# A PE loop whose four value matmuls are issued two and two, with a score job between them

## The chip, the cores and the metric

The kernel runs on one NeuronCore of a Trainium2 chip. The metric is the device time of one launch, in microseconds. The engines are TensorE (PE, its weight loads shown apart as PEld), VectorE (DVE), ScalarE (ACT), GpSimd (POOL) and the sync engine (SP), which issues the DMAs. Each engine works through its own list of instructions in order, and they wait for one another by semaphores.

## The reference

Two parts follow each other for x of shape 8 x 1024 x 256 (batches, tokens, width): a gated attention with 16 heads of width 16, and a two-layer local attention with feed-forward. The change lies in the first. Cut to what matters there:

```python
h = _layernorm(x) * (1 + ca) + sa
inner, outer, v = heads(h @ Wi), heads(h @ Wo), heads(h @ Wv)        # b, 16 heads, 1024, 16
alignment = einsum('bhqd,bhkd->bhqk', inner, outer) / sqrt(16)
attn = softmax(alignment) * aperture[query] * expression[key]
attn = attn / (attn.sum(-1, keepdims=True) + 1e-08)
converged = einsum('bhqk,bhkd->bhqd', attn, v)
x = x + ga * (rotate(converged) @ Wout)
x = x + gb * two_layers_of_local_attention_and_feed_forward(norm(x))
```

## The kernel before

The attention part is an outer loop over the 8 batches and, within a batch, over 64 steps e. The 16 heads go in 4 groups of 4 heads (G), the queries in 2 halves of 512; a group with a half is a unit u (8 of them), and the keys go in 8 blocks of 128 (kc). So e = 8 u + kc.

For each unit two things are computed. **Score jobs** (`score_job`, line 583): queries on partitions, 512 keys in a row, written to one of two PSUM banks, from which DVE takes the row maximum (`maximum`, line 1071). There are 32 jobs for a unit, 256 in a batch; 44 run ahead of step 0 and then four in a step, so that they are used up after step 52. A job may start when DVE has taken the maximum of the job two before it. **Transposed scores** (`st`, line 603): keys on partitions, 512 queries in a row, with the maximum subtracted through three more rows of the operand. A step has two pairs of heads of them; ACT takes the exponential of each pair (line 865) into `pr`. `st` works one step ahead: in step e PE computes the scores of step e + 1.

**Value matmuls** (`pv`, line 613): for each of the 4 heads a stationary operand of 128 keys x 32 columns (16 values, the sum, the gated sum, zeros) and the 512 columns of `pr`, all in fp32. Head h writes partitions 32 h to 32 h + 31 of one PSUM bank, added up over the 8 key blocks. Each fp32 matmul leaves two records in the trace. At the end of a unit ACT copies the bank, PE transposes it back (`result`, line 621, in the third step of the next unit) and DVE normalises it (one step later). In the sixth step of a unit PE transposes the maxima of the next unit (`maxima`, line 592), after five small DVE operations.

Near the end of a batch DVE takes the statistics for the next one (steps 38 to 42), and from step 53 PE transposes and projects the next batch's input in the places where the jobs stood.

PE's order within a step is written out by hand, in the loop `for k in range(4)`: at k = 0 and 1 a pair of transposed scores, at k = 3 the value matmuls, and at each k a job behind that. No scheduler changes it.

Of the kernel before, what the change touches and what calls it, by code (L numbers as in the profile page):

```python
# [27 lines left out]
NT = T // P  # L28
# [5 lines left out]
G = 4  # L34
NG = H // G
# [4 lines left out]
NU = NG * NH  # L40
# [26 lines left out]
def build(nc, x, Wa, ba, We, be, Wi, Wo, Wv, Wout, Wout_sw, head_vec, sgn, wqkv, q_scale, k_scale,  # L67
# [7 lines left out]
    with ctx:  # L75
        def sem(name):
            return ctx.enter_context(nc.semaphore(name))
# [71 lines left out]
        with ExitStack() as scope:  # L149
# [8 lines left out]
                u=tmp(f"u_s{s}", [P, D]),  # L158
# [13 lines left out]
                st=tmp(f"st_s{s}", [P, 2, 6]),  # L172
# [49 lines left out]
        s_vg = sem("s_vg")  # L222
        s_st_ps = sem("s_st_ps")
        s_exp = sem("s_exp")
        s_pv = sem("s_pv")
# [293 lines left out]
        def _(pe):  # L519
# [3 lines left out]
            for n in range(3):  # L523
                for k in range(DC):
                    mm = pe.matmul(psum[0:B, n, :], cT[:, k, :], wmod_sb[:, k, n * HALF:(n + 1) * HALF],
                                   start=(k == 0), stop=(k == DC - 1))
# [5 lines left out]
            def hT_group(b, c, prev):  # L532

                k, hf = c // 2, c % 2
                if c == 0:
                    pe.wait_ge(s_hn, b * 2 + 2)
                if c >= 2:
                    pe.wait_ge(s_hT, b * 4 + c - 1)
                elif prev:
                    pe.wait_ge(s_max, b * (NU * MU) + (c - 1))  # L540
                for t in range(4):
                    mm = pe.transpose(psum[:, 6 + c % 2, t * P:(t + 1) * P], hn[:, 4 * hf + t, k * P:(k + 1) * P], ident[:])
                mm.then_inc(s_hT_ps, 1)

            def project(b, n, k):

                qk, m, h = n // 4, (n // 2) % 2, n % 2
                if n == 0 and k == 0:
                    pe.wait_ge(s_hT, b * 4 + 4)
                if n >= 2 and k == 0:  # L550
                    pe.wait_ge(s_part, b * (4 * BLOCKS) + (4 * (n - 2) + 2))
                mm = pe.matmul(psum[:, 6 + n % 2, :], wi_sb[:, qk, k, m * P:(m + 1) * P],  # L552
                               hT[:, k, h * HALF:(h + 1) * HALF], start=(k == 0), stop=(k == DC - 1))
                if k == DC - 1:
                    mm.then_inc(s_proj, 1)

            def v_tile(b, t, prev):

                if t == 0 and prev:
                    pe.wait_ge(s_exp, b * (NU * 16))  # L560
                if t >= 4:
                    pe.wait_ge(s_v, b * NT + t - 3)
                    pe.wait_ge(s_z, b * NT + t - 3)
                for k in range(DC):
                    mm = pe.matmul(psum[:, t % 4, 0:D + NEA], hT[:, k, t * P:(t + 1) * P], wvea[:, k, :],
                                   start=(k == 0), stop=(k == DC - 1))
                mm.then_inc(s_v_ps, 1)

            def v_done(b):
                pe.wait_ge(s_v, b * NT + NT)  # L570
                pe.wait_ge(s_z, b * NT + NT)

            def score_job(b, q):

                u, m, kh = q // MU, (q % MU) // NH, q % NH
                g, h, a = u // 2, m // (NT // NH), m % (NT // NH)
                if q % (2 * MU) == 0:
                    pe.wait_ge(s_stack_in[g % 2], b * (STACK_IN * 2) + STACK_IN * (g // 2 + 1))
                if q >= 2:
                    pe.wait_ge(s_max, b * (NU * MU) + (q - 1))  # L580
                else:
                    pe.wait_ge(s_part, b * (4 * BLOCKS) + (4 * (6 + q) + 2))
                pe.matmul(psum[:, 6 + kh, :], stack[0:KS, g % 2, 0, u % 2, h, a * P:(a + 1) * P],  # L583
                          stack[0:KS, g % 2, 1, kh, h, :], start=True, stop=True).then_inc(s_s_ps, 1)

            def maxima(b, u):

                pe.wait_ge(s_msplit, b * (NU * 5) + (u * 5 + 5))
                if u > 1:
                    pe.wait_ge(s_conv, b * NU + u - 1)  # L590
                pe.nop(nofuse=True)
                pe.transpose(bank_bf16(4 + u % 2)[0:PART * TU, 0:P], m3[:].rearrange("p a m -> p (a m)"), identb[:]) \
                    .then_inc(s_mT_ps, 1)

            def st(b, e, pair):

                u, kc = e // NT, e % NT
                if kc == 0 and pair == 0:
                    pe.wait_ge(s_m_in[u % 2], FREE + b * (48 * NG) + 48 * (u // 2 + 1))
                if 2 * e + pair >= 2:  # L600
                    pe.wait_ge(s_exp, b * (NU * 16) + (2 * e + pair - 1))
                for h in (2 * pair, 2 * pair + 1):
                    mm = pe.matmul(psum[:, h, :], stack[0:KS + PART, (u // 2) % 2, 1, kc // 4, h, (kc % 4) * P:(kc % 4 + 1) * P],  # L603
                                   stack[0:KS + PART, (u // 2) % 2, 0, u % 2, h, :], start=True, stop=True)
                mm.then_inc(s_st_ps, 1)

            def pv(b, e):
                u, kc = e // NT, e % NT
                pe.wait_ge(s_exp, b * (NU * 16) + (2 * e + 2))
                if kc == 0:  # L610
                    pe.wait_ge(s_vg, b * (NG * 2) + (u // 2 * 2 + 2))
                for h in range(G):
                    mm = pe.matmul(psum[h * VW:(h + 1) * VW, 4 + u % 2, :], vg[:, (u // 2) % 2, kc, h, :],  # L613
                                   pr[:, e % 2, h, :], start=(kc == 0), stop=(kc == NT - 1))
                mm.then_inc(s_pv, 1)

            def result(b, u):

                pe.wait_ge(s_osb, b * NU + u + 1)
                for t in range(NT // NH):  # L620
                    mm = pe.transpose(psum[:, 4 + u % 2, t * P:(t + 1) * P], o_sb[:, t * P:(t + 1) * P], ident[:])
                mm.then_inc(s_oT_ps, 1)

            def cv_group(b, c):

                hf, k = c // 2, c % 2
                if c == 0:
                    pe.wait_ge(s_conv, b * NU + NU)
                for t in range(4):
                    mm = pe.transpose(psum[:, CV_BANKS[c], t * P:(t + 1) * P], cv[:, 4 * hf + t, k * P:(k + 1) * P], ident[:])  # L630
                mm.then_inc(s_cvT_ps, 1)
# [25 lines left out]
            def batch(b, more):  # L657
                for e in range(NU * NT):
                    u, kc = e // NT, e % NT
                    jobs = range(min(AHEAD + 4 * e, NU * MU), min(AHEAD + 4 * e + 4, NU * MU))  # L660
                    ahead = e - NEXT
                    for k in range(4):
                        if k < 2 and e + 1 < NU * NT:
                            st(b, e + 1, k)
                        if k == 3:
                            pv(b, e)
                        if k < len(jobs):
                            score_job(b, jobs[k])
                        if k < 2 and more and 0 <= ahead < 2:
                            hT_group(b + 1, 2 * ahead + k, True)  # L670
                        if k < 2 and more and 2 <= ahead < 2 + BLOCKS:
                            project(b + 1, ahead - 2, k)
                        if k == 1 and kc == 2 and u > 0:
                            result(b, u - 1)
                        if k == 1 and kc == 5 and u + 1 < NU:
                            maxima(b, u + 1)
                if more:
                    for t in range(2):
                        v_tile(b + 1, t, True)
                result(b, NU - 1)  # L680
                if more:
                    for t in range(2, NT):
                        v_tile(b + 1, t, True)
                for c in range(2):
                    cv_group(b, c)
                if more:
                    v_done(b + 1)
                else:
                    pe.wait_ge(s_exp, b * (NU * 16) + NU * 16)
                for c in range(2, 4):  # L690
                    cv_group(b, c)
                if more:
                    start(b + 1, last=b)
                else:
                    for t in range(NT):
                        out_tile(b, t)
# [10 lines left out]
            with pe.Fori(0, B - 1) as b:  # L707
                batch(b, True)
            batch(B - 1, False)

            def w2_block(w, l, n):
# [913 lines left out]
```

## Time and profile before

| | |
|---|---|
| time, median of 3 runs | 5736.5 us (5735.0 to 5745.5) |
| the profiled execution | 5745.5 us, its span 5743.6 us |
| PE busy | 5265.5 us, 92% of the span |
| DVE busy | 4255.0 us, 74% |
| ACT busy | 2725.2 us, 47% |
| GpSimd busy | 1022.7 us, 18% |
| mean granted clock of PE | 0.967 of full speed |

The span runs from the first instruction of the profiled execution to its last; its own time is 1.9 us longer. A busy time is the time in which at least one instruction of that engine was under way, so that matmuls that overlap are not counted twice: the sum of the durations of a group can be far above its busy time.

### The profile page before, as it was taken

How to read it: one execution, taken by the hardware profiler on the slowest of the kernel's cores; microseconds unless marked ns; L12 is line 12 of the kernel's file. 1: busy time of each engine (PE TensorE's matmuls, PEld its weight loads, DVE VectorE, ACT ScalarE, POOL GpSimd, SP SyncE). 2: the span in 40 equal slices, each digit the busy share in tenths (PEclk: the TensorE clock that was granted, in tenths of full speed). 3: DMA queues.
4: the chain of work that ended last, by engine and by line, in shares of the span. 5: the costliest groups of instructions: out<-in, count | busy, mean ns of one | idle time of the engine just before them, and what ended most of it. 6: DMA issues, size and time to landing. Idle time of an engine off the chain costs nothing.

```text
span 5743.6 us, 93748 instructions
## 1 busy us (share of the span) xinstructions
PE 5265.5 (92%) x29772; PEld 3081.9 (54%) x29772; DVE 4255.0 (74%) x11183; ACT 2725.2 (47%) x5409; POOL 1022.7 (18%) x1341
## 2 busy tenths in 40 slices
PE   4989898989898988899999999999999999999998
PEld 1232323232323232577777777776777776777776
DVE  5878686878687876677777777777777777777776
ACT  0535353535353545444444444454454454444544
POOL 1010100101010100222222222222222222222221
PEclk7989898999898999999999999999999999999999
DMA  4332322232323130000000000000000000000000
GB/s 106 94 60 34 60 34 60 33 60 33 60 34 67 35 62 16 33 7 9 8 7 26 13 7 9 8 7 26 12 7 10 6 7 27 11 6 10 6 8 6
DMA packets 163936, 161.02 MB, mean 28 GB/s; under 512 B 26100, under 2 KB 155976, under 8 KB 163408
## 3 DMA queue, kind: packets, MB, share of 16 engines
q1 hardware_dynamic: 163536, 156.42, 13.1%
q8 instruction: 162, 2.65, 0.2%
q14 instruction: 238, 1.95, 0.1%
HBM read 111.48 MB, written 44.09 MB: 27 GB/s over the span
## 4 chain that ended last, share of the span: by engine, by line
PE 68%; DVE 19%; issue 6%; DMA 2%; SPq 2%; POOL 1%; ACT 1%; DVEq 0%; POOLq 0%; ACTq 0%
PE psum L811 13%; PE psum L743 9%; PE psum L613 8%; DVE mx L1071 8%; PE psum L583 7%; PE psum L718 6%; PE psum L782 4%; PE psum L791 4%; PE psum L603 4%; PE psum L774 3%; PE psum L766 3%; PE psum L755 2%; DVE big_s L1267 2%; PE psum L552 2%; DMA stack<-parts_d 1%
## 5 line engine op out<-in xcount | busy, mean ns | idle before, releaser
L1071 DVE TENSOR_REDUCE mx<-psum 128x1 f32<-128x512 f32 x2048 | 1323.2, 686 | 338.9 <-PE psum L583 334.6
L865 ACT ACTIVATE pr<-psum 128x1024 f32<-128x1024 f32 x1024 | 1000.2, 1021 | 1061.3 <-PE psum L603 1061.2
L583 PE MATMUL psum<-stack 96*128 96x512 bf16 x2048 | 833.7, 413 | 187.4 <-DVE mx L1071 89.7
L906 ACT ACTIVATE big_s<-big_s,mxl_s 128x256 f32<-128x256 f32 x1024 | 507.5, 496 | 656.1 <-DVE mxl_s L1275 656.1
L811 PE MATMUL psum<-hlT_s,w_sb 128*128 128x128 f32 (+1 forms) x6144 | 786.9, 281 | 24.3 <-DVE hlT_s L1312 21.9
L811 PEld LDWEIGHTS psum<-hlT_s,w_sb 128*128 128x128 f32 (+1 forms) x6144 | 693.0, 180 | 158.2 <-ACT hlT_s L921 55.3
L743 PE MATMUL psum<-wqkv_sb,uT_s 128*128 128x512 f32 x1536 | 748.7, 610 | 1.0 <-DVE uT_s L1228 1.0
L583 PEld LDWEIGHTS psum<-stack 96*128 96x128 bf16 x2048 | 198.8, 97 | 979.4 <-DVE mx L1071 866.4
L603 PE MATMUL psum<-stack 99*128 99x512 bf16 x2048 | 628.3, 390 | 19.8 <-issue 18.3
L613 PE MATMUL psum<-pr,vg 128*32 128x512 f32 x4096 | 549.4, 610 | 0.4 <-ACT pr L865 0.4
L766 PE MATMUL psum<-kT_s,qz_s 128*128 128x256 f32 x2048 | 517.9, 391 | 0.0
L1267 DVE CUSTOM_DVE_ANT_0 big_s<-psum,mask_s,rn_s 128x256 f32<-128x256 f32 x1024 | 437.3, 476 | 11.4 <-PE psum L766 5.9
L766 PEld LDWEIGHTS psum<-kT_s,qz_s 128*128 128x128 f32 x2048 | 368.1, 192 | 112.5 <-ACT qz_s L898 48.8
L1520 POOL TENSOR_TENSOR rn_s<-ss_s,neghalf 128x8 f32<-128x8 f32 x256 | 419.8, 1655 | 19.0
L888 ACT ACTIVATE pT_s<-psum 128x1024 f32<-128x1024 f32 x128 | 131.1, 1024 | 568.2 <-PE psum L743 566.7
L718 PE MATMUL psum<-w_sb,pT_s 128*128 128x256 f32 (+1 forms) x1536 | 390.2, 396 | 6.5 <-issue 4.7
L743 PEld LDWEIGHTS psum<-wqkv_sb,uT_s 128*128 128x128 f32 x1536 | 265.5, 192 | 230.5 <-issue 198.7
L603 PEld LDWEIGHTS psum<-stack 99*128 99x128 bf16 x2048 | 197.1, 100 | 278.5 <-issue 75.7
L1282 DVE TENSOR_SCALAR big_s<-big_s,rz_s 128x256 f32<-128x256 f32 x1024 | 315.5, 351 | 18.3
L718 PEld LDWEIGHTS psum<-w_sb,pT_s 128*128 128x128 f32 (+1 forms) x1536 | 271.0, 189 | 100.8 <-issue 59.1
L1323 DVE SCALAR_TENSOR_TENSOR pT_s<-psum,b_sb,pT_s 128x128 f32<-128x128 f32 (+1 forms) x768 | 209.2, 342 | 123.2 <-ACT pT_s L929 115.3
L929 ACT ACTIVATE pT_s<-psum,b_sb 128x128 f32<-128x128 f32 (+1 forms) x768 | 216.5, 367 | 167.9 <-PE psum L811 167.2
(166 smaller groups left out, 6534.4 us busy)
## 6 DMA issues: line engine op xcount, KB each, us to landing
stack<-parts_d SPq DMA_DIRECT2D x384, 128.0 KB, 6.4
parts_d<-parts SPq DMA_DIRECT2D x64, 384.0 KB, 2.5
hn<-in_x SPq DMA_DIRECT2D x8, 1024.0 KB, 9.2
xr<-in_x SPq DMA_DIRECT2D x8, 1024.0 KB, 5.7
x_d<-xr SPq DMA_DIRECT2D x8, 1024.0 KB, 4.4
tab<-tab_d SPq DMA_DIRECT2D x32, 256.0 KB, 2.6
mask_s<-in_mask SPq DMA_DIRECT2D x64, 128.0 KB, 2.3
out_x<-o_s SPq DMA_DIRECT2D x64, 128.0 KB, 1.7
```

Of the source, the lines that this page charges most:

```text
L583: pe.matmul(psum[:, 6 + kh, :], stack[0:KS, g % 2, 0, u % 2, h, a * P:(a + 1) * P], stack[0:KS, g % 2, 1, kh, h, :], start=True, stop=True ...
L603: mm = pe.matmul(psum[:, h, :], stack[0:KS + PART, (u // 2) % 2, 1, kc // 4, h, (kc % 4) * P:(kc % 4 + 1) * P], stack[0:KS + PART, (u // 2 ...
L613: mm = pe.matmul(psum[h * VW:(h + 1) * VW, 4 + u % 2, :], vg[:, (u // 2) % 2, kc, h, :], pr[:, e % 2, h, :], start=(kc == 0), stop=(kc == ...
L718: mm = pe.matmul(psum[:, bk, 0:D], hid[0:rows, cc, :], w2_sb[0:rows, l, cc, :], start=(cc == 0), stop=(cc == FC - 1))
L743: mm = pe.matmul(psum[:, bk + m, :], w["uT"][:, l, k * (P + 1):k * (P + 1) + P], wqkv_sb[:, l, k, m * INNER:(m + 1) * INNER], start=(k == ...
L766: mm = pe.matmul(psum[:, bk + h // 2, (h % 2) * 2 * P:(h % 2 + 1) * 2 * P], w["qz"][:, h, :], w["kT"][:, l, h // 2, :], start=True, stop=True)
L811: mm = pe.matmul(psum[0:rows, bk + 1 + m // 4, (m % 4) * P:(m % 4 + 1) * P], w1_sb[:, l, k, col:col + rows], w["hlT"][:, k, :], start=(k = ...
L865: act.activation(pr[:, e % 2, 2 * pair:2 * pair + 2, :], psum[:, 2 * pair:2 * pair + 2, :], ACT.Exp, scale=DH ** -0.5).then_inc(s_exp, 1)
L906: ins = act.activation(w["big"][:, h, :], w["big"][:, h, :], ACT.Exp, bias=w["mx"][:, h:h + 1], accum_out=w["z"][:, h:h + 1])
L1071: dve.tensor_reduce(mx[:, u % 2, m, kh:kh + 1], psum[:, 6 + kh, :], AX.X, ALU.max).then_inc(s_max, 1)
L1267: ins = dve.tensor_tensor_reduce(out=w["big"][:, h, :], in0=psum[:, bk + h // 2, (h % 2) * 2 * P:(h % 2 + 1) * 2 * P], in1=w["mask"][:], s ...
L1520: gp.tensor_tensor(w["rn"][:, half_h], w["ss"][:, half_h], neghalf[:, 0:LH], ALU.pow).then_inc(w["s_rn"], 1)
```

## The change

`pv` gets a third argument, the pair of heads. It is called twice in a step, at k = 2 for heads 0 and 1 and at k = 3 for heads 2 and 3. The waits stand ahead of pair 0, the semaphore is raised behind pair 1.

```diff
-            def pv(b, e):
+            def pv(b, e, pair):
                 u, kc = e // NT, e % NT
-                pe.wait_ge(s_exp, b * (NU * 16) + (2 * e + 2))
-                if kc == 0:
-                    pe.wait_ge(s_vg, b * (NG * 2) + (u // 2 * 2 + 2))
-                for h in range(G):
+                if pair == 0:
+                    pe.wait_ge(s_exp, b * (NU * 16) + (2 * e + 2))
+                    if kc == 0:
+                        pe.wait_ge(s_vg, b * (NG * 2) + (u // 2 * 2 + 2))
+                for h in (2 * pair, 2 * pair + 1):
                     mm = pe.matmul(psum[h * VW:(h + 1) * VW, 4 + u % 2, :], vg[:, (u // 2) % 2, kc, h, :],
                                    pr[:, e % 2, h, :], start=(kc == 0), stop=(kc == NT - 1))
-                mm.then_inc(s_pv, 1)
+                if pair == 1:
+                    mm.then_inc(s_pv, 1)
...
                     for k in range(4):
-                        if k < 2 and e + 1 < NU * NT:
-                            st(b, e + 1, k)
-                        if k == 3:
-                            pv(b, e)
+                        if k < 2:
+                            if e + 1 < NU * NT:
+                                st(b, e + 1, k)
+                        else:
+                            pv(b, e, k - 2)
                         if k < len(jobs):
                             score_job(b, jobs[k])
```

PE's order in a common step of the loop, before: L603 are the transposed scores, L583 the score jobs, L613 the value matmuls, L580 and L601 register work for the waits.

```order
L601 REGISTER_ALU
L603 MATMUL psum<-stack 128x512 x2
L580 REGISTER_ALU
L583 MATMUL psum<-stack 128x512
L601 REGISTER_ALU
L603 MATMUL psum<-stack 128x512 x2
L580 REGISTER_ALU
L583 MATMUL psum<-stack 128x512
L580 REGISTER_ALU
L583 MATMUL psum<-stack 128x512
L613 MATMUL psum<-pr,vg 32x512 x4
L580 REGISTER_ALU
```

The same step in the changed kernel, where the value matmuls are L614:

```order
L601 REGISTER_ALU
L603 MATMUL psum<-stack 128x512 x2
L580 REGISTER_ALU
L583 MATMUL psum<-stack 128x512
L601 REGISTER_ALU
L603 MATMUL psum<-stack 128x512 x2
L580 REGISTER_ALU
L583 MATMUL psum<-stack 128x512
L614 MATMUL psum<-pr,vg 32x512 x2
L580 REGISTER_ALU
L583 MATMUL psum<-stack 128x512
L614 MATMUL psum<-pr,vg 32x512 x2
```

Two of the four moved ahead of the third job; the last job of the step still comes behind all four.

From step 53 on there are no jobs. PE's order there before (L592 is the transpose of the maxima, L542 that of the next batch's input, L588 register work):

```order
L603 MATMUL psum<-stack 128x512 x2
L542 MATMUL psum<-ident,hn 128x128 x4
L588 REGISTER_ALU
L592 MATMUL psum<-identb,m 48x128
L613 MATMUL psum<-pr,vg 32x512 x4
L601 REGISTER_ALU
```

And in the changed kernel:

```order
L603 MATMUL psum<-stack 128x512 x2
L542 MATMUL psum<-ident,hn 128x128 x4
L588 REGISTER_ALU
L592 MATMUL psum<-identb,m 48x128
L614 MATMUL psum<-pr,vg 32x512 x4
L601 REGISTER_ALU
```

The four stand together, as they did before. The order of DVE, ACT, GpSimd and SP is the same in both kernels.

## Rows read from the trace of the kernel before

**Rows 1.** The page's first part: busy time, share of the span, instructions

```profile
PE 5265.5 (92%) x29772; PEld 3081.9 (54%) x29772; DVE 4255.0 (74%) x11183; ACT 2725.2 (47%) x5409; POOL 1022.7 (18%) x1341
```

**Rows 2.** The page's second part: PE's granted clock in tenths, 40 slices

```profile
PEclk7989898999898999999999999999999999999999
```

**Rows 3.** The page's fifth part, value matmuls: busy us, mean ns of one | idle before

```profile
L613 PE MATMUL psum<-pr,vg 128*32 128x512 f32 x4096 | 549.4, 610 | 0.4 <-ACT pr L865 0.4
```

**Rows 4.** Timeline, a common step: start us, us, engine, line, count, [idle before]

```profile
1030.64 0.39 PE L583 MATMUL psum<-stack 96*128 96x512 bf16 x1
...
1031.07 2.59 DVE L1071 TENSOR_REDUCE mx<-psum 128x1 f32<-128x512 f32 x4 [0.56 <-PE psum L583]
...
1031.96 0.90 PE L583 MATMUL psum<-stack 96*128 96x512 bf16 x2
1032.79 1.06 PE L613 MATMUL psum<-pr,vg 128*32 128x512 f32 x8
1033.79 0.39 PE L583 MATMUL psum<-stack 96*128 96x512 bf16 x1
```

**Rows 5.** Chain of waits through the step before: start us, us, what

```profile
1028.58 0.70 DVE mx L1071
...
1029.33 0.39 PE psum L583
1029.72 0.99 PE psum L613 x8
```

**Rows 6.** Timeline of PE, step 54: a full-width fp32 matmul of 512 columns

```profile
1167.88 1.02 PE L552 MATMUL psum<-hT,wi_sb 128*128 128x512 f32 x2
```

**Rows 7.** Two-wide matmuls of the layers, and full-width ones of 128 columns

```profile
L782 PE MATMUL psum<-pT_s,v_s x4096: 272/273/476, 2339.4 to 5718.4; 128*64 128x128 f32 x196
...
3005.06 2.13 PE L782 MATMUL psum<-pT_s,v_s 128*64 128x128 f32 x32
...
1162.67 0.60 PE L542 MATMUL psum<-ident,hn 128*128 128x128 f32 x4
```

**Rows 8.** Timeline of PE, step 50, which holds a result (L621)

```profile
1151.24 0.39 PE L583 MATMUL psum<-stack 96*128 96x512 bf16 x1
...
1152.55 0.38 PE L583 MATMUL psum<-stack 96*128 96x512 bf16 x1
1152.77 0.60 PE L621 MATMUL psum<-ident,o_sb 128*128 128x128 f32 x4
1153.20 0.38 PE L583 MATMUL psum<-stack 96*128 96x512 bf16 x1
1153.52 1.06 PE L613 MATMUL psum<-pr,vg 128*32 128x512 f32 x8
1154.51 0.39 PE L583 MATMUL psum<-stack 96*128 96x512 bf16 x1
```

**Rows 9.** Timeline of PE, maxima transposed in step 13 and in step 53

```profile
1023.35 0.39 PE L583 MATMUL psum<-stack 96*128 96x512 bf16 x1
...
1025.66 0.22 PE L592 MATMUL psum<-identb,m 128*48 128x128 bf16 x1 [0.62 <-DVE m L1087]
...
1027.50 0.39 PE L583 MATMUL psum<-stack 96*128 96x512 bf16 x1
...
1163.45 0.22 PE L592 MATMUL psum<-identb,m 128*48 128x128 bf16 x1 [0.17 <-DVE m L1087]
1163.59 1.06 PE L613 MATMUL psum<-pr,vg 128*32 128x512 f32 x8
```

**Rows 10.** Timeline of PE: value matmuls of steps 51 and 52

```profile
1156.66 1.07 PE L613 MATMUL psum<-pr,vg 128*32 128x512 f32 x8
...
1160.14 1.06 PE L613 MATMUL psum<-pr,vg 128*32 128x512 f32 x8
```

**Rows 11.** Timeline of PE: value matmuls of steps 41 and 42

```profile
1120.79 1.07 PE L613 MATMUL psum<-pr,vg 128*32 128x512 f32 x8
...
1124.53 1.06 PE L613 MATMUL psum<-pr,vg 128*32 128x512 f32 x8
```

## The prediction

> **What bounds the kernel now.** I read the page's first two parts, then one step of the attention loop as a timeline, then the chain of waits through it, and last the steps that differ from the common one. The page puts PE at 92% of the span, DVE at 74% and ACT at 47% [rows 1], and the second part shows PE's granted clock at nine tenths or more in most slices [rows 2]. So PE is the first suspect, but what counts is how the changed stretch runs. That stretch is the step loop of the attention part, in the first 2.3 ms: 8 batches of 64 steps, as the 4096 records of the value matmuls say (4 heads, 2 passes of each fp32 matmul, 512 steps) [rows 3].
>
> A common step, from one score job behind the value matmuls to the next, lasts 1033.79 − 1030.64 = 3.15 us [rows 4]. In it DVE takes four maxima, 2.59 us in a row, after 0.56 us of idle time. PE issues transposed scores and score jobs until the second and third job (the "x2" at 1031.96), then the value matmuls at 1032.79 and the next job 1.00 us after that. The chain through a step goes from a maximum on DVE (0.70) to a score job (0.39) and the value matmuls (0.99) [rows 5], and from there over the next job, the transposed scores and one more job back to DVE. So neither engine is full: the loop is closed through both. The eight records of the value matmuls, 0.61 us each, are busy for only 1.06 us together [rows 4, 3]: the four heads run beside one another, in two passes.
>
> **The change part by part.** No instruction is added. In steps 0 to 52 of each batch, the ones that still have score jobs, PE now issues two heads, a job, the other two heads, a job, in place of a job, four heads, a job. In steps 53 to 63 nothing stands between the halves, so PE's stream is what it was; I cost them at nothing. The wait for the exponentials moves one job forward with the first half. It costs nothing: the scores from which ACT makes them stand a whole step ahead in PE's order, and ACT is busy for 47% of the time [rows 1]. DVE, ACT, GpSimd and the DMA queues keep their order.
>
> *What does a half cost?* No row shows two of these heads alone, so I bound it. Below: half of the four, 0.5 us, if array time went by heads. Above: four passes one behind the other. The two passes of a full-width fp32 matmul of 512 columns are busy for 1.02 us [rows 6]; less one record of 0.61 that leaves 0.41 a pass, and 1.6 us for four. Nearest rows: the two passes of four heads are busy for 1.06 us, only 4% longer than those of one full-width matmul, so a pass does not get cheaper by being narrower. Two-wide matmuls exist in the later layers: 32 records of 128x64 weights, 0.273 us each, fill 2.13 us, that is (2.13 − 0.27) / 15 = 0.124 us for each wave of two, against (0.60 − 0.27) / 3 = 0.11 us for full-width ones of the same 128 columns [rows 7]. So a wave of two costs a whole pass too, between 1.0 and 1.13 of it. I take a half at what the whole costs: 0.99 us until the next job can start (1153.52 to 1154.51), and 0.32 us from a job to a half behind it (1153.20 to 1153.52), where a job that follows a job's like takes 0.22 (1152.55 has its follower at 1152.77) [rows 8]. The extra 0.10 us in front and what the 0.99 holds beyond two passes of 0.45 come with the change between full width and narrow, and are now paid twice.
>
> The Trainium skill speaks of this in "TensorE: Matmul & The Clock Gate", Part 3, the table of measured speedups: three column tiles of 512 columns gain 2.38 times, four row tiles 3.07 times. Taken as a rule, a group costs more the wider it is (1.26 and 1.30 single matmuls), so two heads would be cheaper than four, by an estimate from that page some 0.1 us a half, or 85 us in the whole kernel less than I forecast. The trace does not bear it out for the four heads, which together take 4% longer than one full-width matmul; it is a rival below with a small chance.
>
> *A common step.* After the change PE waits for no one: job 1 is at +1.32 (1031.96 − 1030.64), the first half at +1.64, job 2 at +2.63, the second half at +2.95, the next job at +3.94. Job 2 needs the maximum of job 0, which DVE has at about +1.7; the next job needs that of job 1, at about +2.4 (from +0.43, 0.65 each) [rows 4]. Both are early. So 3.94 against 3.15, +0.79 us. What was hidden before is 0.5 us of PE time in the wait for DVE; what goes in there is a half of 1.3 us.
>
> *A step that gives back a result* (6 in a batch, four transposes behind job 1): the transposes stand at +1.53 and the next matmul could start at +1.96 (1153.20 − 1151.24) [rows 8]. So the first half comes at +2.06 and the step takes 2.06 + 0.99 + 0.32 + 0.99 = 4.36 against 3.27, +1.09 us.
>
> *A step with the transposed maxima* (6): the matmul waits for DVE's five small operations and starts at +2.31 (1025.66 − 1023.35) [rows 9]. The value matmuls can follow 0.14 us behind it (1163.45, 1163.59) [rows 9]. 2.31 + 0.14 + 0.99 + 0.32 + 0.99 = 4.75 against 4.15 (to 1027.50), +0.60.
>
> *The step after DVE's normalisation* (6): before 1160.14 − 1156.66 = 3.48 [rows 10], since DVE's extra work pushed out the jobs. Now DVE has 3.94 − 2.59 = 1.35 us free, so 3.94, +0.46.
>
> *Steps with statistics for the next batch* (5 in each batch but the last): before 1124.53 − 1120.79 = 3.74 [rows 11]. DVE's surplus over a common step fits under 1.35 us. Four of them go to 3.94, +0.20; the one in these rows also holds a result, 4.36, +0.62.
>
> The sum for a batch of 53 changed steps: 31 × 0.79 + 4 × 0.20 + 5 × 1.09 + 0.62 + 6 × 0.46 + 6 × 0.60 = 24.49 + 0.80 + 5.45 + 0.62 + 2.76 + 3.60 = 37.7 us. Seven of these, and the last batch without statistics, 35 × 0.79 + 6 × (1.09 + 0.46 + 0.60) = 40.6 us: 264.0 + 40.6 = 305 us. The work between batches and the layers behind them keep their order and are costed at nothing; a DMA load that lands in the loop gets more time, not less. The profiled execution took 5745.5 us (span 5743.6 and 1.9 around it), so its successor would take 6050; the median of the runs shown is 9 us lower, which gives 6041.
>
> **The rivals.**
> *Faster: a half costs half.* Then the next job comes 0.54 us behind a half (0.99 less one pass of 0.45). A common step is 1.32 + 0.32 + 0.54 + 0.32 + 0.54 = 3.04, −0.11; a result step 3.46, +0.19; a maxima step 3.85, −0.30; the others about −0.1 or nothing. About −4.6 us a batch, −37 in all: some 5700 us. For it: PE does idle in the step and DVE is idle for 0.56 us of 3.15 [rows 4]. Against it: rows 6 and 7. It decides from a half under 0.6 us, where a common step stays at 3.15.
> *No change.* A half at just that 0.6 us; nothing in the rows points there.
> *Slower, but less: narrow groups are cheaper than wide ones,* by 0.1 us a half: 424 steps × 0.2 us = 85 us less, 5956 us.
> *Slower, and more: the halves fall apart where they adjoin.* In steps 53 to 63 the four heads run in two passes only if PE goes on taking the heads of both halves beside one another. If it takes two and two, each of these steps gets two more passes, 0.82 us, in 7 batches and 11 steps: +63 us, 6104. Against it: PE sees the same matmuls in the same order there, and no wait between them.
> *The change does not reach the chip's order.* PE's stream does have the halves apart in 424 steps, so I give this nothing.
>
> **How the numbers follow.** The forecast has 0.85, narrow groups cheaper 0.06, halves falling apart 0.04, a half for half 0.04, no change 0.01. Within the forecast, passes of two between 0.41 and 1.13 × 0.41 = 0.46, where I use 0.45, give over four passes in 424 steps −68 to +17 us; the lower end is the less likely, since it leaves nothing of what a pass of four costs beyond a single one. The clock adds some 15 us either way: each dip in it now meets a PE without idle time, and fewer idle stretches may leave fewer dips. I take 5985 to 6085, which leaves most of the rivals out. Faster by over 0.2% (about what a measurement of this kernel can tell from no change) 0.04, within it 0.01, slower 0.95.
>
> **What would show each step right or wrong.** Of the changed kernel: value matmuls in groups of four records that are busy for about 1.05 us each, not 0.6; job to half 0.32 us and half to job 0.99; a common step of 3.94 us with DVE idle for about 1.3 us in two gaps, and PE's busy share in the loop near 100%; DVE's 2.59 us of maxima no longer in one piece; result steps 4.36, maxima steps 4.75; steps 53 to 63 as before, and the layers too. PE's busy time on the value matmuls would rise from 549 us [rows 3] by 424 × 1.06 to about 1000 us. I am wrong if four records are busy for clearly less than 1 us, or if the steps keep near 3.15.

## The result, and the profile after

The changed kernel takes 6024.9 us (median of 4 runs, 6024.6 to 6032.8) where the kernel before takes 5741.0 (median of 4): a ratio of 1.0499, 95% interval 1.0484 to 1.0514. It is 284 us slower; 305 us slower was forecast. The 6041 us forecast lay only 16 us too high, and not 21, because the median of the kernel before is 5741.0 us here and was 5736.5 when the forecast was made.

The page of the changed kernel, its first and second part, its groups of maxima and of value matmuls:

```profile
span 6027.8 us, 93748 instructions
...
PE 5630.7 (93%) x29772; PEld 3135.8 (52%) x29772; DVE 4292.4 (71%) x11183; ACT 2725.3 (45%) x5409; POOL 1024.0 (17%) x1341
...
PEclk7999999999999999989999999999999999999999
...
L1074 DVE TENSOR_REDUCE mx<-psum 128x1 f32<-128x512 f32 x2048 | 1358.3, 689 | 583.5 <-PE psum L583 577.8
...
L614 PE MATMUL psum<-pr,vg 128*32 128x512 f32 x4096 | 989.6, 607 | 0.4 <-ACT pr L868 0.4
```

and the group of maxima on the page of the kernel before:

```profile
L1071 DVE TENSOR_REDUCE mx<-psum 128x1 f32<-128x512 f32 x2048 | 1323.2, 686 | 338.9 <-PE psum L583 334.6
```

The number of instructions is the same, and one record of the value matmuls is as long as before (607 against 610 ns). But the time in which at least one of them runs went from 549.4 [rows 3] to 989.6 us. Fewer of them run side by side. PE's wait for the exponentials ahead of them is 0.4 us in all, as before. DVE's idle time ahead of its maxima grew from 338.9 to 583.5 us: it waits more for PE.

The chain of waits through a common step of the changed kernel (start us, us, what), to be held against [rows 5]:

```profile
1095.78 0.98 PE psum L614 x4
1096.76 0.32 PE psum L583
1097.09 0.98 PE psum L614 x4
1098.07 0.32 PE psum L583
1098.39 0.43 PE psum L603 x2
1098.82 0.22 PE psum L583
1099.04 0.43 PE psum L603 x2
1099.48 0.22 PE psum L583
1099.69 0.98 PE psum L614 x4
```

From 1095.78 to 1099.69 the chain holds PE alone: 3.91 us, a step, without one wait for DVE. Before, a maximum of 0.70 us stood in each turn of the loop. The two pieces of 0.98 us are the two halves. Each is as long as the whole group was (0.99 in [rows 5]), with four records in it instead of eight.

The timeline of the changed kernel, the rows of PE and DVE that matter in a common step:

```profile
1098.00 0.39 PE L583 MATMUL psum<-stack 96*128 96x512 bf16 x1
...
1098.43 2.00 DVE L1074 TENSOR_REDUCE mx<-psum 128x1 f32<-128x512 f32 x3 [0.61 <-PE psum L583]
...
1099.31 0.38 PE L583 MATMUL psum<-stack 96*128 96x512 bf16 x1
1099.62 1.05 PE L614 MATMUL psum<-pr,vg 128*32 128x512 f32 x4
1100.61 0.39 PE L583 MATMUL psum<-stack 96*128 96x512 bf16 x1
1100.93 1.05 PE L614 MATMUL psum<-pr,vg 128*32 128x512 f32 x4
1101.04 0.69 DVE L1074 TENSOR_REDUCE mx<-psum 128x1 f32<-128x512 f32 x1 [0.61 <-PE psum L583]
1101.91 0.39 PE L583 MATMUL psum<-stack 96*128 96x512 bf16 x1
```

DVE's four maxima are no longer in one piece as in [rows 4]: three run, DVE waits 0.61 us for the job behind the first half, takes one, and waits 0.61 us again.

### The profile page after: what moved, and what is told of

Its sections match the earlier page's. It is cut to its first block, busy times and chain, and to the rows that moved or that the text cites. A ratio compares the mean times of both kernels' runs of the same rounds, so it can differ in the third digit from the quotient of the medians.

```text
span 6027.8 us, 93748 instructions
## 1 busy us (share of the span) xinstructions
PE 5630.7 (93%) x29772; PEld 3135.8 (52%) x29772; DVE 4292.4 (71%) x11183; ACT 2725.3 (45%) x5409; POOL 1024.0 (17%) x1341
## 4 chain that ended last, share of the span: by engine, by line
PE 77%; DVE 13%; issue 5%; DMA 2%; SPq 1%; POOL 1%; ACT 1%; DVEq 0%; POOLq 0%; ACTq 0%
PE psum L614 15%; PE psum L814 12%; PE psum L746 9%; PE psum L583 8%; PE psum L603 7%; PE psum L721 5%; PE psum L785 4%; PE psum L794 4%; PE psum L777 3%; PE psum L769 3%; DVE mx L1074 3%; PE psum L758 2%; DVE big_s L1270 2%; PE psum L552 2%; DMA stack<-parts_d 1%
## 5 line engine op out<-in xcount | busy, mean ns | idle before, releaser
L1074 DVE TENSOR_REDUCE mx<-psum 128x1 f32<-128x512 f32 x2048 | 1358.3, 689 | 583.5 <-PE psum L583 577.8
L614 PE MATMUL psum<-pr,vg 128*32 128x512 f32 x4096 | 989.6, 607 | 0.4 <-ACT pr L868 0.4
L583 PE MATMUL psum<-stack 96*128 96x512 bf16 x2048 | 823.9, 406 | 106.4 <-DMA stack<-parts_d 54.4
L583 PEld LDWEIGHTS psum<-stack 96*128 96x128 bf16 x2048 | 198.0, 97 | 1085.2 <-DVE mx L1074 930.0
L603 PE MATMUL psum<-stack 99*128 99x512 bf16 x2048 | 623.2, 387 | 19.8 <-issue 18.5
L603 PEld LDWEIGHTS psum<-stack 99*128 99x128 bf16 x2048 | 196.2, 99 | 283.0 <-issue 70.5
L1485 POOL TENSOR_TENSOR vg<-hn,zt 128x512 f32<-128x512 f32 x32 | 33.9, 1058 | 1627.4 <-PE psum L614 1118.4
```

The source lines that it names most:

```text
L1074: dve.tensor_reduce(mx[:, u % 2, m, kh:kh + 1], psum[:, 6 + kh, :], AX.X, ALU.max).then_inc(s_max, 1)
```

## The experiments

Theory A is the one of the prediction: a group of value matmuls costs its two passes and the change of width, however many heads stand side by side in it, so the split doubled the cost. The rivals: B, the time goes by heads; C, moving matmuls ahead of the third job starves DVE; D, narrow groups are cheaper; E, only the change of width costs and not the columns; F, the loop is still closed through DVE.

### Two heads left out of the group

```diff
-                for h in range(G):
+                for h in range(G if kc in (0, NT - 1) else 2):
```

> The kernel before, but in six of every eight steps (key blocks 1 to 6) only heads 0 and 1 get their value matmul; those of heads 2 and 3 are left out there, the first and last block keep all four. Theory A (a group costs its two passes however many heads stand side by side): a group of two heads takes as long as one of four, about 1.05 us busy and 0.99 us to the next job, the common step stays at 3.15 us and the time at that of before, within 10 us. Rival B (time goes by heads): the group takes half as long, some 0.5 us less in 48 of 64 steps, so up to 190 us less than before.

Measured: 5737.8 us, ratio 0.9995 (0.9986 to 1.0004). The timeline of PE:

```profile
1033.46 1.05 PE L613 MATMUL psum<-pr,vg 128*32 128x512 f32 x4
1034.45 0.39 PE L583 MATMUL psum<-stack 96*128 96x512 bf16 x1
```

Half of the value matmuls are gone from six steps in eight, and no time with them. The group of four records is busy for 1.05 us and the next job comes 0.99 us behind its start, as behind all four heads [rows 8]. In this kernel one could object that DVE's wait covers a saving. But the 0.99 us is not ended by a wait: the maximum that this job needs was through at 1033.74, 0.7 us before the job started. Rival B is out.

### One head and three

```diff
-                for h in (2 * pair, 2 * pair + 1):
+                for h in ((0,), (1, 2, 3))[pair]:
```

> The changed kernel with the four heads split 1 and 3 instead of 2 and 2. Theory A: both groups take two passes, 1.05 us busy each, the common step is 3.91 us as in the changed kernel, and the time is 6025 us within 8. Rival B (by heads): the first group would be busy for clearly less than the second. Rival D (a group gets dearer with its width, by some 0.1 us from two to four heads): the three would show more than the one, by 0.05 us or so.

Measured: 6026.7 us, ratio 1.0494 (1.0478 to 1.0510), the same as the changed kernel. PE's timeline:

```profile
1096.45 1.04 PE L614 MATMUL psum<-pr,vg 128*32 128x512 f32 x2
1097.43 0.39 PE L583 MATMUL psum<-stack 96*128 96x512 bf16 x1
1097.75 1.06 PE L614 MATMUL psum<-pr,vg 128*32 128x512 f32 x6
1098.74 0.39 PE L583 MATMUL psum<-stack 96*128 96x512 bf16 x1
```

One head is busy for 1.04 us and three for 1.06. With the two of e1 at 1.05 and the four at 1.06 [rows 4] that is the whole price of width: 0.02 us over three more heads. Rival D is out as well. The Trainium skill, "TensorE: Matmul & The Clock Gate", Part 3, puts the span of a packed group at one matmul plus about 4 ns for each further tile. The trace shows (1.06 − 1.04) / 3 = 7 ns for each further head, somewhat more than that and as small beside a group of 1.05 us. The speedups from the same part, read as the prediction read them, give an estimate of 1.30 single matmuls for four; here four take 1.06 / 1.04 = 1.02 of one.

### All four heads, one job earlier

```diff
-                        if k == 3:
+                        if k == 2:
                             pv(b, e)
```

> The kernel before with all four heads in one group, but one job earlier, ahead of the third job instead of the fourth: the move without the split. Theory A: only the second group costs, so the time stays near before. By the loop job 2, two maxima on DVE, job 1, value matmuls, job 2 (0.43 + 1.30 + 0.23 + 0.32 + 0.99) a common step is 3.27 instead of 3.15 us, and the whole 20 to 80 us slower than before. Rival C (what costs is the value matmuls getting ahead of the third job, which starves DVE): most of the 284 us come back, 200 or more.

Measured: 5723.5 us, ratio 0.9967 (0.9955 to 0.9979), 20 us faster, where 20 to 80 us slower was expected by theory A and 200 or more by rival C. So rival C is out, and my estimate of the step was too high. The timeline:

```profile
1030.60 1.06 PE L613 MATMUL psum<-pr,vg 128*32 128x512 f32 x8
1031.60 0.60 PE L583 MATMUL psum<-stack 96*128 96x512 bf16 x2
1032.03 2.52 DVE L1071 TENSOR_REDUCE mx<-psum 128x1 f32<-128x512 f32 x4 [0.63 <-PE psum L583]
...
1033.44 0.38 PE L583 MATMUL psum<-stack 96*128 96x512 bf16 x1
```

From group to group a common step takes 3.15 us, as before. From job 2 at 1031.60 the two maxima are through at 1032.03 + 2 × 0.63 = 1033.29, job 1 starts at 1033.44 and the next group 0.31 us after that, 3.15 in all; I had put 1.30 and 0.23 where 1.26 and 0.15 stand. By the starts of the transposed scores in both traces, result steps take 3.58 instead of 3.28 us, and the five steps with statistics 3.14 to 3.40 instead of 3.62 to 3.74. There, as I read it, the statistics sit on DVE ahead of the maximum of job 0, for which the group no longer has to wait; I had not looked at those steps. Over all batches the steps with statistics give 16 us and the other result steps take 13 back. All 64 steps together are 9 us shorter, and of these some 5 are a fall of the clock that this trace lacks (below). The other 14 of the 23 us between the two spans lie between batches and in the layers, which the edit does not touch. So the runs do not show that the move by itself makes the kernel 20 us faster, only that it does not cost.

### Four heads, split by columns

```diff
+                        split = len(jobs) == 4 and kc in (1, 2, 3, 4, 5, 6)
+                        if k == 2 and split:
+                            pv(b, e, 0, HALF // 2)
                         if k == 3:
-                            pv(b, e)
+                            pv(b, e, HALF // 2 if split else 0, HALF)
```

The last two arguments are the query columns that the group works on.

> The kernel before, but in key blocks 1 to 6 of the steps that have jobs the value matmuls are split by query columns: all four heads on columns 0 to 255, a job, all four heads on columns 256 to 511. The extra change between narrow and full width stays, the extra passes go, since each pass has half the columns. Theory A: each group is followed by the next job 0.54 us after its start; a common split step is 3.04 us (PE without a wait) instead of 3.15, a maxima step 3.85 instead of 4.15, a result step 3.46 instead of 3.27; in all 20 to 40 us faster than before. Rival E (the change between narrow and full width is what costs, not the passes): a group costs about 0.99 whatever its columns, the split steps take 3.9 us and the whole is some 200 us slower.

Measured: 5721.7 us, ratio 0.9964 (0.9951 to 0.9978), 21 us less than before, where theory A had 20 to 40. The timeline:

```profile
1030.36 0.60 PE L623 MATMUL psum<-ident,o_sb 128*128 128x128 f32 x4
1030.89 0.64 PE L614 MATMUL psum<-pr,vg 128*32 128x256 f32 x8
1031.46 0.39 PE L583 MATMUL psum<-stack 96*128 96x512 bf16 x1
1031.78 0.64 PE L614 MATMUL psum<-pr,vg 128*32 128x256 f32 x8
1031.89 0.69 DVE L1076 TENSOR_REDUCE mx<-psum 128x1 f32<-128x512 f32 x1 [0.64 <-PE psum L583]
1032.35 0.39 PE L583 MATMUL psum<-stack 96*128 96x512 bf16 x1
```

This kernel makes as many changes of width as the changed one in these steps. It has more records, 8 in each half, and is faster than before. A half is busy for 0.64 us, with the next job 0.57 us behind its start, against 1.05 and 0.98 for two heads over all columns; 0.54 was expected. Rival E is out: columns are what costs. The two sizes also part the price: 256 columns more take 0.99 − 0.57 = 0.42 us in two passes, so 512 columns take 0.84 us, and 0.15 us of the 0.99 is fixed; with the 0.10 us more in front of a narrow group (0.32 where a job behind a job has 0.22) that is 0.25 us a group that does not go by columns. It is an estimate from two sizes.

The value matmuls differ from the score jobs in two things, in width and in type (fp32 beside bf16). A row of the kernel before, in step 54, parts the two:

```profile
1167.44 0.61 PE L603 MATMUL psum<-stack 99*128 99x512 bf16 x2
1167.88 1.02 PE L552 MATMUL psum<-hT,wi_sb 128*128 128x512 f32 x2
1168.74 0.60 PE L603 MATMUL psum<-stack 99*128 99x512 bf16 x2
```

A full-width fp32 matmul of 512 columns among bf16 ones starts (1167.88 − 1167.44) / 2 = 0.22 us behind the one ahead of it, and the next starts 0.86 us behind it, two passes of 0.43. Neither the 0.10 us in front nor the 0.13 to 0.15 behind is there. So the fixed price comes with the narrow groups and not with fp32.

By the starts of the transposed scores, as for e3, the common split step takes 3.08 us, not 3.04, maxima steps 3.92 instead of 4.15, result steps 3.52 instead of 3.28. Of the 23 us that steps 0 to 52 are shorter in the two traces, some 7 are the fall of the clock that this trace lacks too.

### Cheaper maxima, after the change and before

```diff
-                dve.tensor_reduce(mx[:, u % 2, m, kh:kh + 1], psum[:, 6 + kh, :], AX.X, ALU.max).then_inc(s_max, 1)
+                dve.tensor_reduce(mx[:, u % 2, m, kh:kh + 1], psum[:, 6 + kh, 0:HALF // 2], AX.X, ALU.max).then_inc(s_max, 1)
```

> The changed kernel, but DVE takes each maximum over only the first 256 of the 512 scores (the other half is left out of the maximum), so a maximum costs DVE about 0.42 instead of 0.69 us. Theory A (after the change PE is the bound in the step loop and waits for nobody): a common step stays at 3.91 us; only the maxima steps, where PE waits for DVE, gain 0.3 us each, so 10 to 20 us less than the changed kernel, about 6010 us. Rival F (the loop is still closed through DVE, and the split lengthened that loop): the common step falls as it does in the kernel before, and 100 us or more come off.

> The kernel before with the same cut maxima (half of the scores left out of each). Its common step is closed through a maximum on DVE, so it should fall from 3.15 to PE's own 2.85 us, with maxima steps and steps with statistics falling as well: 100 to 150 us less than before, about 5620 us. By rival F the gain would be the same as in e5.

Measured: after, 5953.3 us, ratio 1.0362 (1.0346 to 1.0378), 72 us less than the changed kernel, where 10 to 20 were expected; before, 5538.1 us, ratio 0.9641 (0.9627 to 0.9656), 208 us less, where 100 to 150 were expected. Both totals were missed, while the common steps came out nearly as expected. A common step of each, first the changed kernel with the cut maxima:

```profile
1206.26 1.05 PE L614 MATMUL psum<-pr,vg 128*32 128x512 f32 x4
...
1210.17 1.05 PE L614 MATMUL psum<-pr,vg 128*32 128x512 f32 x4
```

and the kernel before with them:

```profile
1207.34 0.39 PE L583 MATMUL psum<-stack 96*128 96x512 bf16 x1
...
1208.65 0.64 PE L583 MATMUL psum<-stack 96*128 96x512 bf16 x2
1209.22 1.07 PE L613 MATMUL psum<-pr,vg 128*32 128x512 f32 x8
1210.21 0.39 PE L583 MATMUL psum<-stack 96*128 96x512 bf16 x1
```

The first is 1210.17 − 1206.26 = 3.91 us, as with full maxima: PE waits for nothing there, and rival F is out. The second is 1210.21 − 1207.34 = 2.87 us instead of 3.15. Summed over steps 0 to 52 in both traces, the cut takes 6 us off the changed kernel's loop and 132 us off the other's. What both expectations left out is the work between batches, where 44 jobs run ahead: there the cut took 57 and 66 us. Two things changed in these stretches, and no run parts them: a maximum that a job waits for is shorter, and the mean granted clock rose from 0.82 to 0.90 in the changed kernel and from 0.79 to 0.90 in the one before. Step 0 itself got longer in both, from 5.7 to 6.5 us and from 4.8 to 5.1.

The pair also shows what the wait for DVE had hidden. PE's own common step before the change is at most 2.87 us (a little wait is left in it: the two jobs at 1208.65 start 0.64 − 0.39 = 0.25 us apart, where 0.22 is usual). So about 0.28 us of each 3.15 was a wait; the split put 3.91 − 2.87 = 1.04 us more on PE, and 0.76 of it could not hide.

### A version faster than both

```diff
+                        split = len(jobs) == 4 and kc in (1, 3, 4, 5, 6)
+                        early = e in (39, 40, 42)
+                        if k == 2 and split:
+                            pv(b, e, 0, HALF // 2)
-                        if k == 3:
-                            pv(b, e)
+                        if k == (2 if early else 3):
+                            pv(b, e, HALF // 2 if split else 0, HALF)
```

> The split by columns of e4, but not in result steps (key block 2), where it cost 0.25 us each, and with the undivided group one job earlier in steps 39, 40 and 42 of each batch, where that took 0.3 to 0.6 us off the steps with statistics. By the step tables of e3 and e4: five result steps back at 3.28 (-1.2 us a batch), steps 39, 40 and 42 at 3.4, 3.15 and 3.4 (-1.1 us), in all 15 to 20 us below e4, about 5705 us, 0.6% below the kernel before. Rival: the step behind an early group gives the gain back, and the time stays at e4's.

Measured: 5696.0 us (5 runs), ratio 0.9918 (0.9904 to 0.9932), 26 us below e4, where 15 to 20 were expected, and 50 below the kernel before in the same comparison. Steps 0 to 52 are together 17 us shorter than e4's in the two profiled executions, as expected; most of the rest lies between batches, where the edit changes nothing, and its cause was not tested. The rival was partly right: the step behind step 42 took 0.4 us more than in e4.

## Why the prediction was right, and where it was off

*The mechanism.* A half costs the whole: 0.99 us to the next job was taken and 0.98 measured, 1.05 us busy as forecast, 0.32 us from a job to a half behind it. e1 shows it apart from the change, and e2 for other widths. PE became the only engine in the chain, and DVE is idle in two gaps of 0.61 us, 1.2 us a step where 1.3 was said.

*The common step.* 3.94 was predicted, 3.91 measured. The first half starts 0.31 us behind job 1 (1099.31, 1099.62), not 0.32, and each half takes 0.98. Two parts of the working were off without moving this sum. The prediction says that 0.5 us of PE time was hidden in the wait for DVE and that a half of 1.3 us goes in; e6 shows a wait of about 0.28 us and 1.04 us added, since a half also takes the place of one 0.22 us from job to job. And it takes a pass at 0.45 us, where e4 gives 0.42, with more of the 0.99 fixed.

*Result and maxima steps.* Predicted 4.36 and 4.75. The timeline of the changed kernel, steps with a result (L623) and, in an earlier stretch, with transposed maxima (L592):

```profile
1101.91 0.39 PE L583 MATMUL psum<-stack 96*128 96x512 bf16 x1
...
1104.32 0.22 PE L592 MATMUL psum<-identb,m 128*48 128x128 bf16 x1 [0.72 <-DVE m L1090]
1104.47 1.05 PE L614 MATMUL psum<-pr,vg 128*32 128x512 f32 x4
...
1106.76 0.39 PE L583 MATMUL psum<-stack 96*128 96x512 bf16 x1
...
1285.88 0.39 PE L583 MATMUL psum<-stack 96*128 96x512 bf16 x1
...
1287.41 0.60 PE L623 MATMUL psum<-ident,o_sb 128*128 128x128 f32 x4
1287.94 1.05 PE L614 MATMUL psum<-pr,vg 128*32 128x512 f32 x4
...
1290.23 0.39 PE L583 MATMUL psum<-stack 96*128 96x512 bf16 x1
```

The result step is 1290.23 − 1285.88 = 4.35 us. The maxima step in these rows is 1106.76 − 1101.91 = 4.85, the first of its batch, which was 4.25 before; the next four take 4.74. The sixth, step 45, takes 5.38 in the batches with statistics, and 4.76 before where the clock did not fall: its length was missed by 0.6 us in both kernels, its gain was not. The half follows the transpose of the maxima by 0.15 us, for which 0.14 was read from step 53. The step after the normalisation and those with statistics are at 3.91, which is +0.43 and +0.17 us; in the prediction +0.46 and +0.20.

*Steps 53 to 63.* Costed at nothing, and they took nothing: most take 3.69 us in both traces, and their sum is the same. In step 53 of the changed kernel, at 1300.52, all eight records stand in one group of 1.07 us. So the heads of adjoining halves do run side by side, and the rival of the halves falling apart is out.

*Where the 21 us too many came from.* Three terms. The steps were each sized up to 0.03 us too high, which makes some 7 us over 424 steps. The clock was left at "15 us either way", where it gave one way. And the stretches between batches were costed at nothing, and got shorter. In five of the seven batches with statistics, the granted clock of the kernel before fell to its lower level (1.2 GHz) around step 46, and the changed kernel has no such fall. One window of each kernel around that step (us, busy of each engine, granted clock, DMA share, GB/s), before and then after:

```profile
1137.00:1141.00 4.00, 4.00 (x16) 1.15 (x16) 1.97 (x4) 1.64 (x2) 3.85 (x3) 0.57 0.02 3
```

```profile
1268.00:1272.00 4.00, 4.00 (x19) 1.07 (x20) 3.01 (x7) 0.83 (x1) 3.85 (x4) 1.00 0.02 3
```

Before, the window behind the transpose of the maxima ran at 0.57 of the full clock: with 1.2 GHz as half of it, the fall held for (1 − 0.57) / 0.5 × 4 = 3.4 us. After, the window in that place ran at the full clock. Steps 45 and 46 together gained 0.05 us in those batches instead of 1.39, which is 6.7 us less over five. The seven stretches between batches went from 57.2 to 55.9 us in the mean, 9.5 us in all; their mean granted clock was 0.79 before and 0.82 after, which fits, and was not tested by itself. The layers took 3 us more. The sum over the steps 0 to 52 in the two traces is +291 us, between batches −9.5, ahead of the first batch and in its first steps −1, the layers +3: +284, as the two spans have it (6027.8 − 5743.6). Against the 305 us forecast that is 7 + 6.7 + 9.5 + 1 − 3 = 21 us.

Why the clock fell there stays open. In the kernel before, PE had waited 0.61 and 1.23 us for DVE in the steps ahead of the fall. But in the fifth and seventh batch of the same trace it waited just as long and the clock did not fall, and in the changed kernel it waited 1.25 us at that place, at the full clock. e1, e4, e6 and e7 have no such fall, and e3 has one in the first batch only. Each kernel has one trace, so how much this differs from one execution to the next is not known; the 13 us between the fastest and slowest of the four runs of the kernel before leave room for it.

## What to carry to other kernels

In these runs, narrow matmuls that stand side by side cost little more than one matmul. So a group like this one is better cut along its columns than across its members: half the heads cost as much as all of them (0.98 us to the next job, against 0.99), half the columns about 0.6 of it (0.57). Before cutting work to fill an engine's wait, size the wait (here 0.28 us of a step, seen by making the other engine cheaper) against what the cut itself adds (1.04 us). And look at the steps that are not the common one: with the group moved by one job the common step kept its length, while the 35 steps with statistics gave 16 us and the other result steps took 13 of them back.

## What the runs showed that was not expected

- Width is nearly free: 1.04, 1.05, 1.06 and 1.06 us busy for one, two, three and four heads of 32 columns each, fp32, 512 columns.
- A narrow group between full-width matmuls has a fixed price of about 0.25 us at the full clock: 0.10 in front and 0.15 behind, beyond 0.42 us for each 256 columns. A full-width fp32 matmul in such a place has none.
- Cutting each maximum from 512 to 256 elements takes it from 0.69 to 0.42 us, and 57 to 66 us come off the seven stretches between batches, in which the granted clock rose too; the cut gave 6 us in the changed kernel's whole loop.
